# The y sum of a selective scan, made by accumulating transposes and turned back

**Trace summary.** The page is one execution under the profiler, slowest core; times in us unless marked ns, Lnnn a source line. Parts: engine busy times, 40 slices in busy tenths (PEclk is TensorE's granted clock), DMA queues, the critical chain, the costliest instruction groups (busy, mean ns, idle before and its releaser), DMA issues.

```text
span 1471.1 us, 16302 instructions
## 1 busy us (share of the span) xinstructions
PE 1324.0 (90%) x5376; PEld 817.8 (56%) x5376; DVE 1129.1 (77%) x1351; ACT 1024.8 (70%) x1784; POOL 909.0 (62%) x574
## 2 busy tenths in 40 slices
PE   5879999978999987999986999999599999789997
PEld 3345655435555536777632565553355555467774
DVE  3589999658999947856554999996599998487563
ACT  3678988467888854555466988875688986555554
POOL 1168888326889845565502888880388888545652
PEclk9989999988999997999998999999799999889998
DMA  5112222012232310000001232320133322000000
GB/s 157 33 50 87 97 90 94 15 33 58 89 96 88 94 36 0 1 1 0 1 29 32 83 90 94 94 72 0 32 86 94 93 87 72 0 1 1 1 1 29
DMA packets 52006, 77.60 MB, mean 53 GB/s; under 512 B 6257, under 2 KB 18514, under 8 KB 51922
## 3 DMA queue, kind: packets, MB, share of 16 engines
q1 hardware_dynamic: 51922, 76.56, 17.4%
HBM read 73.92 MB, written 2.62 MB: 52 GB/s over the span
## 4 chain that ended last, share of the span: by engine, by line
PE 56%; POOL 24%; DVE 8%; ACT 7%; issue 4%; SPq 0%; DMA 0%; POOLq 0%; DVEq 0%; ACTq 0%
POOL hs L429 22%; PE ps L866 19%; PE ps L757 14%; PE ps L709 7%; PE ps L774 3%; PE ps L811 2%; PE ps L789 2%; PE ps L692 2%; PE ps L742 2%; DVE hs L1054 2%; POOL last L425 2%; ACT dBu L464 1%; ACT dBu L466 1%; PE ps L858 1%; PE ps L672 1%
## 5 line engine op out<-in xcount | busy, mean ns | idle before, releaser
L429 POOL TENSOR_TENSOR hs<-hs,work 128x1024 f32<-128x1024 f32 x256 | 607.9, 2376 | 65.4 <-DVE hs L1054 56.6
L757 PE MATMUL ps<-hs,ident 128*128 128x512 f32 x1024 | 491.9, 605 | 15.4 <-POOL hs L429 15.3
L551 ACT ACTIVATE tok<-work,A_s 128x512 f32<-128x512 f32 x512 | 341.6, 714 | 76.5 <-DVE hs L1054 67.4
L540 ACT ACTIVATE dBu<-sp,BT 128x256 f32<-128x256 f32 x768 | 330.9, 494 | 36.0 <-DVE sp L1026 36.0
L709 PEld LDWEIGHTS ps<-ident,dBu 128*128 128x128 f32 x2048 | 239.9, 142 | 143.7 <-issue 115.9
L1054 DVE TENSOR_TENSOR_SCAN hs<-tok,ps 128x512 f32<-128x512 f32 x256 | 298.3, 1207 | 25.6 <-PE ps L709 17.5
L1054 DVE TENSOR_TENSOR_SCAN hs<-tok,last,ps 128x512 f32<-128x512 f32 x256 | 313.4, 1266 | 5.1 <-PE ps L709 4.6
L709 PE MATMUL ps<-ident,dBu 128*128 128x128 f32 x2048 | 268.2, 274 | 12.9 <-ACT dBu L540 11.3
L434 POOL TENSOR_TENSOR glo<-dBu,ghi 128x512 fp32r<-128x512 f32 x144 | 189.3, 1315 | 143.4 <-ACT ghi L607 143.4
L757 PEld LDWEIGHTS ps<-hs,ident 128*128 128x128 f32 x1024 | 177.1, 191 | 167.2 <-issue 134.5
L866 PE MATMUL ps<-xhi,w_parts 128*128 128x512 f32 x576 | 195.6, 421 | 2.5 <-ACT dBu L615 2.2
(11 more groups left out here) (146 smaller groups left out, 1249.6 us busy)
## 6 DMA issues: line engine op xcount, KB each, us to landing
work<-C_rows SPq DMA_DIRECT2D x256, 256.0 KB, 3.1
tok<-in_L_attn_x SPq DMA_DIRECT2D x4, 512.0 KB, 5.3
w_s<-in_L_ffn_w SPq DMA_DIRECT2D x2, 1024.0 KB, 9.0
out<-tok SPq DMA_DIRECT2D x4, 512.0 KB, 3.4
dBu<-in_L_attn_in_proj_w SPq DMA_DIRECT2D x1, 512.0 KB
C_rows<-hs SPq DMA_DIRECT2D x8, 64.0 KB, 1.9
w_s<-in_L_ffn_sw SPq DMA_DIRECT2D x3, 128.0 KB, 4.4
dBu<-in_L_attn_out_proj_w SPq DMA_DIRECT2D x1, 256.0 KB
```

Of the source, the lines that this page charges most:

```text
L429: nc.gpsimd.tensor_tensor(slot(hC, k), slot(hs, k), Cn[:, k % DEEP, :].unsqueeze(1).broadcast_to([P, HF, BANK]), ALU.mult).then_inc(hC_rea ...
L540: act.activation(dBu[:, k % DEEP, b * HF * P:(b + 1) * HF * P], duT[x_][c][:, b // 2, b % 2, :], ACT.Copy, scale=BT[:, x_, c * BLOCKS + b, ...
L551: act.activation(slot(dA, k)[:, f, :], delta[x_][:, f, c * BANK:(c + 1) * BANK], ACT.Exp, scale=A_s[:, l, f, n:n + 1]).then_inc(dA_ready, 1)
L757: ins = nc.tensor.matmul(ps[:, 2 + f, :], ident[:, :], slot(hC, k)[:, f, :], start=False, stop=n == N - 1)
```

**Old kernel.**

| | before |
|---|---|
| time, median of 3 runs | 1474.7 us (1472.71 to 1475.24) |
| profiled execution | 1472.93 us |
| its span | 1471.1 us |
| PE busy | 1324.0 us, 90% |
| PEld busy | 817.8 us, 56% |
| DVE busy | 1129.1 us, 77% |
| ACT busy | 1024.8 us, 70% |
| POOL busy | 909.0 us, 62% |
| mean granted clock of PE | 0.958 |

**Task.**

```python
# per layer (two layers), batch 4, 1024 steps, d_inner 256, state size n = 16, all float32
xs, res = split(rmsnorm(h) @ Wi.T + bi)
u = silu(depthwise_conv1d(xs))
dlt, B, C = split(u @ Wx.T)
delta = softplus(dlt @ Wdt.T + bdt)
for t in range(1024):                      # the selective scan
    dA = exp(delta[t][..., None] * A)
    state = dA * state + (delta[t] * u[t])[..., None] * B[t][:, None, :]
    y[t] = einsum('bdn,bn->bd', state, C[t])
y = (y + u * D) * silu(res)
h = h + y @ Wo.T + bo
# then rmsnorm, layernorm, a mixture of 8 experts (top 2) with a shared expert, layernorm
```

**Change tried.** The u*D term no longer starts the sum. For each unit, eight float32 transposes of 128 by 128 blocks of `hC` accumulate in banks 2 and 3, so that the sum stands with time on the partitions. In the first eight units of a chunk one matmul of a block of u with the diagonal of D is added. ScalarE copies the finished sum of a chunk to SBUF (into the buffers `z`, free in the scan), TensorE turns it back by eight transposes into banks 0 and 1 (4 and 5 for the last chunk of a layer), and VectorE multiplies by the gate from there, two units later than before. The order of the units stays.

```diff
--- before.py
+++ after.py
@@ -248,6 +248,8 @@
         h_ready = sem("h_ready")
         hC_ready = sem("hC_ready")
         y_added = sem("y_added")
+        y_kept = sem("y_kept")
+        y_turned = sem("y_turned")
         parts_made = sem("parts_made")
         cw_spread = sem("cw_spread")
         gate_made = sem("gate_made")
@@ -324,6 +326,8 @@
 
             return (p * NL + l) * 2 * NC + q
 
+        ysave = [t[:, PAD:PAD + L] for t in z]
+
         def batch(t, p, x_):
 
             return t[2 * p + x_:2 * p + x_ + 1].rearrange("b (t p) d -> p (b t) d", p=P)
@@ -551,12 +555,21 @@
                             act.activation(slot(dA, k)[:, f, :], delta[x_][:, f, c * BANK:(c + 1) * BANK], ACT.Exp,
                                            scale=A_s[:, l, f, n:n + 1]).then_inc(dA_ready, 1)
 
+                    def keep_y(k):
+
+                        q = k // N
+                        act.wait_ge(y_added, unit_number(p, l, k) + 1)
+                        act.activation(ysave[q % 2], ps[:, 2:4, :], ACT.Copy).then_inc(y_kept, 1)
+
                     def scan():
                         products(0)
                         for k in range(len(SCAN)):
                             decays(k)
                             if k + 1 < len(SCAN):
                                 products(k + 1)
+                            if k >= 2 and SCAN[k - 2][2] == N - 1:
+                                keep_y(k - 2)
+                        keep_y(len(SCAN) - 1)
 
                     second_half(0)
                     first_half(1)
@@ -736,10 +749,35 @@
                                                       xd[x_][R:R + N, t * P:(t + 1) * P], ident[R:R + N, R:R + N])
                     ins.then_inc(B_turned, 1)
 
-                def start_y(l, x_, c):
-
-                    for f in range(HF):
-                        nc.tensor.matmul(ps[:, 2 + f, :], Ddiag[:, l, f, :], u[x_][:, f, c * BANK:(c + 1) * BANK], start=True, stop=False)
+                def y_block(b, f):
+
+                    return ps[:, 2 + b // 2, ((b % 2) * HF + f) * P:((b % 2) * HF + f + 1) * P]
+
+                def add_y(l, k):
+
+                    n = SCAN[k][2]
+                    for b in range(BLOCKS):
+                        for f in range(HF):
+                            ins = nc.tensor.matmul(y_block(b, f), slot(hC, k)[:, f, b * P:(b + 1) * P], ident[:, :], is_transpose=True,
+                                                   start=n == 0 and b % 2 == f == 0, stop=n == N - 1 and b % 2 == f == 1)
+                    ins.then_inc(y_added, 1)
+
+                def add_u(l, k):
+
+                    x_, c, n = SCAN[k]
+                    if n < BLOCKS * HF:
+                        b, f = divmod(n, HF)
+                        t = c * BANK + b * P
+                        nc.tensor.matmul(y_block(b, f), u[x_][:, f, t:t + P], Ddiag[:, l, f, :], start=False, stop=False)
+
+                def turn_back(l, q, bank):
+
+                    pe.wait_ge(y_kept, duT_number(p, l, q) + 1)
+                    for b in range(BLOCKS):
+                        for f in range(HF):
+                            at_ = (b * HF + f) * P
+                            ins = nc.tensor.transpose(ps[:, bank + f, b * P:(b + 1) * P], ysave[q % 2][:, at_:at_ + P], ident[:, :])
+                    ins.then_inc(y_turned, 1)
 
                 def scan(l):
 
@@ -747,19 +785,18 @@
                         U = unit_number(p, l, k)
                         if n == 0 and k > 0:
                             turn_product(k + FRONT)
-
-                            before = SCAN[k - 1]
-                            pe.wait_ge(dve_done, at(dve_of, p, f"gated{before[1]}{l}{before[0]}"))
-                            start_y(l, x_, c)
+                            turn_back(l, k // N - 1, 0)
 
                         after(pe, hC_ready, U)
-                        for f in range(HF):
-                            ins = nc.tensor.matmul(ps[:, 2 + f, :], ident[:, :], slot(hC, k)[:, f, :], start=False, stop=n == N - 1)
-                        ins.then_inc(y_added, 1)
+                        add_y(l, k)
+                        add_u(l, k)
                         if n > 0 or k == 0:
                             turn_product(k + FRONT)
                         if n == 4 and k // N + 1 < 2 * NC:
+                            if k > N:
+                                pe.wait_ge(dve_done, at(dve_of, p, f"gated{SCAN[k - N][1]}{l}{SCAN[k - N][0]}"))
                             turn_du(k // N + 1)
+                    turn_back(l, 2 * NC - 1, 4)
 
                 for x_ in pair:
                     pe.wait_ge(x_in[x_], 16 * p + 16)
@@ -820,7 +857,6 @@
 
                     turn_B(l)
                     turn_du(0)
-                    start_y(l, 0, 0)
                     for k in range(FRONT):
                         turn_product(k)
                     scan(l)
@@ -1057,8 +1093,9 @@
                     def gated(k):
 
                         x_, c, _ = SCAN[k]
-                        after(dve, y_added, unit_number(p, l, k))
-                        nc.vector.tensor_tensor(halves(u[x_], c), halves(gate[x_], c), ps[:, 2:2 + HF, :], ALU.mult).then_inc(dve_done, 1)
+                        dve.wait_ge(y_turned, duT_number(p, l, k // N) + 1)
+                        bank = 0 if k + 1 < len(SCAN) else 4
+                        nc.vector.tensor_tensor(halves(u[x_], c), halves(gate[x_], c), ps[:, bank:bank + HF, :], ALU.mult).then_inc(dve_done, 1)
 
                     positive(1)
                     positive(0)
@@ -1073,8 +1110,8 @@
                             dve.wait_ge(C_kept, 16 * 2 * (p * NL + l + 1))
                         state(k)
                         share(k + 2)
-                        if k >= RING and SCAN[k - RING][2] == N - 1:
-                            gated(k - RING)
+                        if k >= 4 and SCAN[k - 4][2] == N - 1:
+                            gated(k - 4)
                         if SCAN[k][2] == 8 and k // N + 1 < 2 * NC:
                             keep_duT(k // N + 1)
                     gated(len(SCAN) - 1)
```

**Predicted.** In the scan stages three engines were taken to run at about one pace, TensorE 98.09 and VectorE 97.27 of 100 us busy. 1474.7 - 8 (scans) + 6 (seams) + 6 (layer ends) gave about 1479 us, range 1464 to 1493.

**Effect.** The kernel needs nearly the same time, 0.45% more.

| | before | after |
|---|---|---|
| time, median of 5 runs each | 1474.89 us (1472.71 to 1475.62) | 1482.33 us (1477.54 to 1482.63) |
| ratio to before, 95% interval | | 1.0045 (1.0028 to 1.0062) |
| profiled execution, its span | 1472.93 us, 1471.1 us | 1482.33 us, 1480.5 us |
| PE busy | 1324.0 us, 90% | 1187.7 us, 80% |
| PEld busy | 817.8 us | 910.1 us |

The change took 136 us of busy time off TensorE, and the kernel still became 7.4 us slower. The next rows are of the kernel after: the window that answers to the earlier trace rows, the two scan groups of its page (now line 1090), and in a second fence its longest group of waits by GpSimd on TensorE (engine line waited for: us in total, times, longest us).

A forecast was written before the change was run, and what follows sets the result against it.

The forecast's parts named there:

- TensorE has 0.85 us less to do per unit: Scan stages: the 1.9 us y sum becomes eight transposes of 1.04 us, about 0.85 us per unit off TensorE.
- Only waits on the product transposes can be won in the scans, 8 us: Scans: VectorE's own work stays, so only its waits, 17.5 plus 4.6 us, can be won; 8 us counted.
- Each seam costs 0.6 us more: 12 inner seams between chunks: ScalarE's wait and copy delay its next work, 11 us for 10.4, 6 us in all.
- Each layer end costs 1.6 us more: Four layer ends: 1.83 us becomes 1.1 of sum, 1.2 of copy, 1.1 of turning back, about 6 us in all.
- At layer starts nothing changes: Layer starts: part of VectorE's listed waits lies there and was taken as unchanged; no gain or loss counted.

**Why the prediction was right in its direction, and which of its steps failed.**

The time was forecast at 1479 us, slower by 4; it came out at 1482.3 us, slower by 7.4 (ratio 1.0045, 1.0028 to 1.0062), inside the range of 1464 to 1493. Behind that total two terms were off, in opposite senses, and one was missing. Forecast against the profiled runs: the scans outside the seams -8 and -21.8 us, the seams +6 and +7.5, the layer ends +6 and +11.9, everything else 0 and +11.7. That the sum came out within 4 us is luck, as errors of 14 us on one side and 19 on the other nearly cancel.

**The main cause.** What the lighter sum wins is paid back in two ways: by the new hops at seams and layer ends, which the forecast had, and by TensorE's clock, which it didn't have and which turns the small win that was left into a loss. For the hops, with the copy and the turn back left out and the gate multiplication put back to its old place, the changed kernel takes 1436.9 us, 45 us less, and 38 less than the kernel before. For the clock, the change makes TensorE's work lighter, and TensorE then waits more and falls to its lower clock at the layer ends and starts and at seven of the 12 seams. At a layer end the same eight transposes take 1.09 us and then 1.95 us, at a granted clock of 0.51. With dead matmuls filling TensorE's gaps at the layer ends alone the changed kernel took 1472.8 us, at the layer starts alone 1475.8 us, and at both 1467.9 us, in place of 1482.3. At a filled layer end the granted clock is 1.00 in place of 0.69 over the 7.2 us of it, and the transposes take 1.09 us again. So about 14 us of the time are the clock's, and with these taken back the change wins 7 us (ratio to before 0.9952, 0.9937 to 0.9967). The falls at the seams are left in that kernel.

**TensorE has 0.85 us less to do per unit.** Right. The two matmuls of a unit's sum took 1.9 us, the eight transposes take 1.09 us, and TensorE's busy share in the scan stage fell from 98% to 79%.

**Only waits on the product transposes can be won in the scans, 8 us.** Mis-sized. The scans outside the seams became 21.8 us shorter. Of the three stretches of eight units away from the seams in a layer, two took 22.75 us before and take 21.26 us after, the third 22.88 and 21.98. The step took the waits that the rows listed for VectorE (22 us) and cut them down by guess. TensorE also carried the turning of delta*u: right behind it one unit's scans waited 0.74 us for product transposes before, and they don't after. And not every wait stood in the page's idle column: VectorE's quarter of the products, 256 equal instructions, took 100.1 us before and 93.1 us after, so 7 us of waiting lay in the lengths of these records (0.33 us for most, 1.56 us for one at a seam).

**Each seam costs 0.6 us more, 11 us in place of 10.4 from the last state of the old chunk to the end of the first new sum, because ScalarE waits and copies ahead of its next decays and products.** The size came out, and the mechanism only in part: the stretches of eight units around a seam take 289.9 us over the 12 seams where they took 282.4, so 0.6 us each and 7.5 us in all, for 6 forecast. The way that was priced is 11.0 us in the mean, but this is a mean of two kinds. At the five seams at which the clock stays full it is 10.1 us, less than before, and at the seven at which it falls it is 11.4 to 11.7 us. What makes a seam longer at the full clock, by about 0.4 us, comes later, as the rows of one such seam have it (no run tests it alone): VectorE multiplies by the gate for 1.2 us right ahead of the fifth unit's scans, after GpSimd has freed a buffer of states at 398.25. Estimated from the stretches at full clock (23.95 us for 23.60, and 23.80 for 23.38 in the run with filled layer starts), 4.5 of the 7.5 us are there without the clock and 3 are the clock's. GpSimd waits 3.3 us for the new sum at each seam in the mean, where it waited 2.8 before; the trace of before puts that wait down to VectorE, whose scans had ended 1.6 us earlier, and the forecast was right to put it down to the sum. With the copy and the turn back left out and the gate multiplication two units earlier, GpSimd doesn't wait for TensorE at all, each seam is 2.4 us shorter, and the kernel takes 1436.9 us.

**Each layer end costs 1.6 us more, by a copy and a turn back less a shorter sum.** Half of it. Scan end to out projection went from 4.3 to 7.3 us. With the gaps filled it is 5.6 us, so the longer chain costs 1.3 us and the clock 1.7 us. Without the two hops and at the full clock the end takes 3.4 us, so the hops by themselves are 2.2 us and the shorter sum gives back 0.9. The forecast took the lengths of 1.1 us from the middle of the scan, where TensorE is busy and its clock full, and used them at a place where TensorE waits between short pieces of work.

**At layer starts nothing changes.** This step failed. The change also moves the two u*D matmuls away from the layer start, where they cost next to no time since ScalarE's products were awaited anyhow. They kept TensorE busy. Without them it stood idle 2.66 us (0.50 before), and the first product transposes took 1.97 us in place of 1.10. Putting the two matmuls back as dead work made the kernel 6.5 us faster, of which about 2 us are between the out projections and the first scans; the rest came from out projections, scans and two layer ends.

**What the forecast left out altogether** is that time can be lost where hardly any code changes. From the out projection to the next first scan, the span of the profiled run grew by 11.7 us: 1.0 us in each of the four out projections, 0.9 us at each layer's first product transposes, and about 4 us elsewhere. The dead matmuls took back all of the first and most of the second. Of the 4 us, 1.7 lie where the second pair of sequences enters: the averages of the first norm took 5.40 us in place of 3.70 us, at a granted clock of 0.72 in place of 1.00. With both kinds of dead matmuls in place 4.9 us of the 11.7 remained (727.7 us against 722.8 before), and why the clock is lower there is open.

The Trainium skill (TensorE: Matmul & The Clock Gate, in HAM oscillation — how this bites in real kernels) tells of a kernel in which bursts of matmuls between waits for DMA lose the full clock at each wait, and pay for it at each burst. The layer ends here agree, with 1.95 us in place of 1.09, though the waits here are for GpSimd and ScalarE and only 1.1 to 1.5 us long.

**What to carry to other kernels.**

When a change takes work off TensorE, read the granted clock at the places where TensorE is thin: stage ends, stage starts, anything with a hand-over between engines. Price pieces there by rows from such places, not by rows from the busy middle, and treat useless-looking work that fills a wait as something that may hold the clock up. Look at every seam and not at one: two kinds of seam, told apart by the clock, gave a mean here that neither of them has. If an engine is at 98% in a stage where another is at 97%, relieving it can win more than the listed waits, as some waits stand in the lengths of records. A new hop through another engine's in-order queue (here ScalarE's copy) costs that engine's later work too, and shows up at a third engine.

**What the runs showed of the hardware that was not expected.**

TensorE's clock can stay full on transposes alone. In this window of the kernel after, with nothing on TensorE but transposes of the last units of a layer, TensorE is busy 8.61 of 11.2 us and the granted clock is 1.00:

```profile
506.80:518.00 11.20, 8.61 (x71) 7.66 (x72) 11.20 (x15) 10.84 (x22) 10.17 (x5) 1.00 0.32 96
```

It also rose on them. At a layer start TensorE did only transposes from 341.57 us to 350.42, and at 350.83 us eight of them took 1.04 us in place of 1.97:

```profile
348.66 1.97 PE L761 MATMUL ps<-ident,hs 128*128 128x128 f32 x8 [0.28 <-POOL hs L433]
350.42 0.58 PE L771 MATMUL ps<-Ddiag,work 128*128 128x128 f32 x2
350.83 1.04 PE L722 MATMUL ps<-ident,dBu 128*128 128x128 f32 x8
```

The Trainium skill (TensorE: Matmul & The Clock Gate, Part 4: PE-mode transpose) says that the full clock doesn't engage for transposes, as they don't count as busy in the same way. These float32 transposes differ from that, and the measurement decides.

Dead work of 0.6 and three times 1.02 us per layer end, put into waits, made the kernel 9.5 us faster in four layer ends. Giving an engine more to do repaired a part of what giving it less to do had cost.
